# Carrying the third normalisation's mean and variance into the fourth instead of measuring them, with a new order of the work on every engine

## The chip, the cores and the metric

One Trainium2 chip, eight cores, one program on all of them with different data and no traffic between the cores. The metric is the device time of the slowest core in microseconds.

## The reference, cut to what matters

`x` is 128 graphs of 128 nodes with 256 features, in float32. Four layers follow one another, each with a residual and a normalisation over the 256 features of a node:

```python
def _layernorm(x, axis=-1, eps=1e-05):
    m = jnp.mean(x, axis=axis, keepdims=True)
    v = jnp.var(x, axis=axis, keepdims=True)
    return (x - m) / jnp.sqrt(v + eps)

x = _layernorm(x + L0(x))   # A: masked attention, 8 heads, projection, a normalisation inside
x = _layernorm(x + L1(x))   # B: attention with biases and an additive mask
x = _layernorm(x + L2(x))   # C: graph convolution: norm_adj @ (x @ weight) + bias
x = _layernorm(x + L3(x))   # D: with W1 = W2 = adj
# L3: A = W1 x; C = W2 x + b; out = max over nodes m of relu(A[m] + (C - A)[n])
```

In the last layer W1 and W2 are the same matrix, so `C - A` is the bias b of a row, and L3 gives one number per row: relu(max over the row of `adj @ x`, plus b). A number that is the same along a row drops out of the last normalisation but for its rounding. The rows that D normalises are therefore the output rows of C plus a constant each, and C's output has, by its own normalisation, mean (m - m) * rstd and variance v * rstd * rstd, where m, v and rstd are C's.

## The kernel before

Each core has 16 graphs in 8 pairs. A *unit* is one attention on one pair: `("A", p)` or `("B", p)`. The 16 units are numbered u = 0 to 15: 0, 1, 2 are A; then B and A alternate from u = 3 (B, pair 0) to u = 13 (B, pair 5); 14 and 15 are B (pairs 6 and 7). The work of layers C and D on a pair goes by the number of its B unit. The last unit is done in two parts, one graph each, from its attention values on.

Every engine has its own program, written out as a list of calls: a beginning, a function `step(u)` run for u = 3 to 13, and an end. Nothing is scheduled at run time; each call waits on semaphores and is executed in the order of the list, so a call that waits holds up all behind it on its engine. In short:

- TensorE (PE): `project`, `project_v` (12 matmuls each, weights split in a high and a low part), `score_mask` and `score` (32 small matmuls on four row groups), `probs_transpose(u, n)` for the four quarters n of the probabilities, `values` (32 small matmuls), `output`, `mix` and `convolve` (layer C), `pool_product` (layer D), and at the end some `keep_warm` products on zeros.
- ScalarE (ACT): `exps` (one exponential per head, reading the scores in PSUM), copies of PSUM to SBUF (`save_q`, `save_k`, `save_v`, `save_probs`, `heads_hi`, `mix_hi`), `seed_scores`, which writes the mask into score banks 2 and 3, `pool_rectify`, and `result_by_scalar`, the last normalisation of units 13, 14 and of the first part of 15.
- VectorE (DVE): `row_max` (four per unit), `invert`, the low parts of splits, the residual additions `add_resid`, `statistics(s, u)` for the normalisations s = I (inside A), A, B, C, D, the normalisations `normalise_*`, `pool_terms` (row maximum of the product with adj), `pool_centre`, `normalise_d`.
- GpSimd (POOL): `scale_probs` (probabilities by the inverse sums), residuals with bias, and `inverse_root(s, u)`, which raises variance plus eps to the power -0.5.

`statistics` is for each graph a `bn_stats` over 256 elements (L1164), then `bn_aggr` (L1168), then a sum of variance and eps (L1174) that releases `inverse_root`. For D it reads `x_in_D`, the output of `normalise_c` (L1183). `pool_centre` (L1281, or L1275 and L1278) needs D's mean and the rectified maximum; `normalise_d` needs `pool_centre` and `rstd_D`. Layer C's own mean, variance and rstd have one buffer each, D's have two. The four score banks are used by every unit in turn; the other four PSUM banks are a ring.

Three things tie the units together: `score_mask(u + 1)` and the seeds wait for `invert(u, 1)`, which waits for all exponentials of u; `score(u + 1, 0)` waits for both seeds; and `values(u, part)` waits for the copies of the transposed quarters and of v.

Of the kernel before, what the change touches and what calls it, by code (L numbers as in the profile page):

```python
# [25 lines left out]
ALU = mybir.AluOpType  # L26
# [4 lines left out]
P = 128  # L31
D = 256
# [32 lines left out]
def gnn_kernel(nc, a, out, batches):  # L65
# [20 lines left out]
    with ExitStack() as ctx:  # L86
# [73 lines left out]
        stats = {s: sb(f"stats_{s}", [P, NB, 6]) for s in norm_of}  # L160
        mean_var_n = {s: [sb(f"mean_var_{s}{n}", [P, NB, 3]) for n in range(2 if s == "D" else 1)] for s in norm_of}
        var_eps_n = {s: [sb(f"var_eps_{s}{n}", [P, NB]) for n in range(2 if s == "D" else 1)] for s in norm_of}
        rstd_n = {s: [sb(f"rstd_{s}{n}", [P, NB]) for n in range(2 if s == "D" else 1)] for s in norm_of}
# [40 lines left out]
        stats_ready = {s: sem(f"stats_ready_{s}") for s in norm_of}  # L204
# [136 lines left out]
        def _(pe):  # L341
# [253 lines left out]
            project_v(0)  # L595
            project(1, 0, "q")
            probs_transpose(0, 0)
            probs_transpose(0, 1)
            score_mask(1)
            score(1, 0)  # L600
            score(1, 2)
            score(1, 1)
# [7 lines left out]
            project(2, 0, "q")  # L610
            probs_transpose(1, 1)
            probs_transpose(1, 0)
            project_v(1)
            score_mask(2)
            score(2, 0)
            score(2, 2)
            score(2, 1)
            score(2, 3)
            probs_transpose(1, 3)
            probs_transpose(1, 2)  # L620
            transpose_input(3)
            project_v(2)
            values(1)
            project(3, 0, "q")
            output(1)
            transpose_graph()
            project(3, 1, "k")

            def step(u):
                if is_unit(u, "B"): project_v(u)  # L630
                if is_unit(u, "B"): score_mask(u)
                if is_unit(u - 5, "B"): pool_product(u - 5)
                if is_unit(u + 1, "B"): transpose_input(u + 1)
                if is_unit(u - 1, "B"): probs_transpose(u - 1, 1)
                if is_unit(u - 1, "A"): probs_transpose(u - 1, 0)
                if is_unit(u - 1, "A"): probs_transpose(u - 1, 2)
                if is_unit(u - 1, "A"): probs_transpose(u - 1, 1)
                if is_unit(u, "B"): score(u, 0)
                if is_unit(u, "A"): score_mask(u)
                if is_unit(u, "B"): score(u, 1)  # L640
                if is_unit(u - 1, "B"): probs_transpose(u - 1, 0)
                if is_unit(u, "A"): score(u, 0)
                if is_unit(u, "B"): score(u, 2)
                if is_unit(u, "B"): score(u, 3)
                if is_unit(u - 1, "A"): probs_transpose(u - 1, 3)
                if is_unit(u, "A"): score(u, 1)
                if is_unit(u, "A"): score(u, 2)
                if is_unit(u, "A"): score(u, 3)
                if is_unit(u - 1, "A"): values(u - 1)
                if is_unit(u - 1, "B"): probs_transpose(u - 1, 2)  # L650
                if is_unit(u - 2, "B"): mix(u - 2)
                if is_unit(u - 1, "B"): probs_transpose(u - 1, 3)
                if is_unit(u, "A"): project_v(u)
                if is_unit(u - 3, "B"): convolve(u - 3)
                if is_unit(u + 1, "A"): project(u + 1, 0, "q")
                if is_unit(u - 1, "B"): values(u - 1)
                if is_unit(u - 1, "A"): output(u - 1)
                if is_unit(u + 1, "B"): project(u + 1, 0, "q")
                if is_unit(u + 1, "B"): project(u + 1, 1, "k")
                if is_unit(u - 1, "B"): output(u - 1)  # L660
                if is_unit(u + 1, "A"): project(u + 1, 1, "k")

            for u in steps:
                step(u)

            convolve(last_unit - 4)
            probs_transpose(last_unit - 2, 0)
            score_mask(last_unit - 1)
            probs_transpose(last_unit - 2, 1)
# [968 lines left out]
```

## Time and profile before

| what | us |
|---|---|
| median of three runs | 223.0 (222.69 to 245.55) |
| the profiled execution | 222.66 |
| its span, slowest core | 220.9 (cores 220.0 to 220.9) |
| busy: PE, ACT, DVE, POOL | 212.7, 196.2, 179.2, 146.0 |
| granted TensorE clock | full on all cores throughout |

The span runs from the first to the last instruction of a core. The profiled execution took 1.8 us more than its span and 0.3 us less than the median.

### The profile page before, as it was taken

To read this page: it belongs to the slowest core of one execution; us is meant where nothing else is said; L and a number is where in the kernel's file an instruction comes from. 1 tells how busy PE (TensorE), PEld (TensorE's weight loads), DVE (VectorE), ACT (ScalarE), POOL (GpSimd) and SP (SyncE) were. 2 spreads that over 40 slices of the span, in tenths; PEclk is the share of its full clock that TensorE was granted. 3 is DMA by queue.
4 is the path that set the end of the run, shared out by engine and by line. 5 is a ranking of instruction groups with operands and counts; after the bars stand their busy time and mean duration, and the time that the engine had idled before them with its cause. 6 is when DMAs were issued, how large, how long until landed. Compare 5 with 4: busy or idle time off the path is not lost.

```text
span 220.9 us, 6445 instructions; the slowest of 8 cores (220.0 to 220.9 us)
## 1 busy us (share of the span) xinstructions
PE 212.7 (96%) x2319; PEld 183.0 (83%) x2319; DVE 179.2 (81%) x495; ACT 196.2 (89%) x748; POOL 146.0 (66%) x161
## 2 busy tenths in 40 slices
PE   7888999999999999999999999999999999999994
PEld 3676888979898989988998999898998988798751
DVE  1361797899987779787988799887999988988995
ACT  4289999999999999899999999999999989995363
POOL 3047778465958585669578685879586746888741
PEclk9999999999999999999999999999999999999999
DMA  7991340101100201010101000100001000002012
GB/s 168 280 300 52 83 109 3 49 3 49 25 27 3 47 9 43 4 47 3 47 3 49 3 3 1 50 0 4 0 3 47 1 3 0 4 0 98 0 53 95
DMA packets 5072, 9.80 MB, mean 44 GB/s; under 512 B 560, under 2 KB 944, under 8 KB 5040
## 3 DMA queue, kind: packets, MB, share of 16 engines
q1 hardware_dynamic: 5040, 9.38, 14.7%
q8 instruction: 19, 0.31, 0.6%
q14 instruction: 13, 0.11, 0.2%
HBM read 7.28 MB, written 2.10 MB: 42 GB/s over the span
## 4 chain that ended last, share of the span: by engine, by line
PE 58%; ACT 27%; DVE 7%; issue 3%; DMA 3%; POOL 1%; SPq 1%; DVEq 0%
ACT probs L831 13%; PE ring L412 13%; PE ring L490 10%; PE ring L465 8%; PE ring L428 7%; PE scores L455 6%; ACT pT L845 5%; PE ring L478 5%; PE ring L552 3%; DMA stage_A<-in_w_A 3%; PE scores L441 2%; ACT scores L841 1%; ACT v L820 1%; ACT oT_hi L853 1%; DVE x_in_D L1183 1%
## 5 line engine op out<-in xcount | busy, mean ns | idle before, releaser
L1500 POOL TENSOR_TENSOR probs<-probs,inv_denom 128x512 f32<-128x512 f32 x64 | 66.7, 1056 | 42.2 <-DVE inv_denom L1130 42.2
L831 ACT ACTIVATE probs<-scores,neg_max 128x128 f32<-128x128 f32 x256 | 89.1, 494 | 0.7 <-DVE neg_max L1125 0.6
L831 ACT ACTIVATION_READ_ACCUMULATOR probs<-scores,neg_max 128x1 f32 x256 | 71.4, 304 | 0.0
L1125 DVE TENSOR_REDUCE neg_max<-scores 128x4 f32<-128x512 f32 x64 | 39.9, 684 | 5.0 <-PE scores L455 4.9
L845 ACT COPY pT<-ring 128x512 f32<-128x512 f32 x64 | 37.9, 681 | 3.9 <-PE ring L465 3.8
L465 PE MATMUL ring<-ident,probs 128*128 128x128 f32 x256 | 35.4, 276 | 1.5 <-POOL probs L1500 1.5
L465 PEld LDWEIGHTS ring<-ident,probs 128*128 128x128 f32 x256 | 28.7, 141 | 6.1 <-issue 1.8
L455 PE MATMUL scores<-kT,qT 32*128 32x128 f32 x512 | 20.9, 286 | 0.1
L455 PEld LDWEIGHTS scores<-kT,qT 32*128 32x128 f32 x512 | 17.7, 186 | 3.9 <-issue 2.9
L478 PE MATMUL ring<-pT,v 128*32 128x128 f32 x512 | 18.9, 278 | 0.1
L1464 POOL TENSOR_TENSOR xT_lo<-x_turned,xT_hi 128x512 fp32r<-128x512 f32 x8 | 10.2, 1273 | 12.0 <-ACT xT_hi L792 12.0
L478 PEld LDWEIGHTS ring<-pT,v 128*32 128x32 f32 x512 | 12.3, 109 | 4.8 <-ACT pT L845 2.0
L1130 DVE RECIPROCAL inv_denom<-scores 128x8 f32<-128x8 f32 x32 | 6.6, 205 | 10.5 <-ACT probs L831 10.3
L1469 POOL TENSOR_TENSOR resid_C<-x_in_C,later_rows 128x512 f32<-128x512 f32 (+1 forms) x9 | 10.4, 1154 | 7.0 <-DVE x_in_C L1183 7.0
L412 PE MATMUL ring<-xT_hi,w_hi_A 128*128 128x256 f32 x64 | 13.5, 292 | 0.6 <-ACT w_hi_A L783 0.6
L412 PE MATMUL ring<-xT_lo,w_hi_A 128*128 128x256 f32 x64 | 13.0, 284 | 0.6 <-POOL xT_lo L1464 0.6
L412 PE MATMUL ring<-xT_hi,w_hi_B 128*128 128x256 f32 x64 | 13.5, 292 | 0.1
L820 ACT COPY v<-ring 128x512 f32<-128x512 f32 x16 | 11.2, 700 | 2.4 <-PE ring L428 2.3
L412 PE MATMUL ring<-xT_hi,w_lo_A 128*128 128x256 f32 x64 | 12.9, 283 | 0.0
L412 PE MATMUL ring<-xT_lo,w_hi_B 128*128 128x256 f32 x64 | 12.7, 279 | 0.0
L412 PE MATMUL ring<-xT_hi,w_lo_B 128*128 128x256 f32 x64 | 12.7, 279 | 0.0
L1136 DVE TENSOR_TENSOR oT_lo<-ring,oT_hi 128x512 fp32r<-128x512 f32 x14 | 9.6, 686 | 2.9 <-ACT oT_hi L853 2.9
(167 smaller groups left out, 587.7 us busy)
## 6 DMA issues: line engine op xcount, KB each, us to landing
x_turned<-in_x_turned SPq DMA_DIRECT2D x8, 256.0 KB, 3.9
x_in_A<-in_x SPq DMA_DIRECT2D x8, 256.0 KB, 3.7
out<-result SPq DMA_DIRECT2D x7, 256.0 KB, 2.1
stage_A<-in_w_A SPq DMA_DIRECT2D x4, 256.0 KB, 5.8
stage_B<-in_w_B SPq DMA_DIRECT2D x2, 512.0 KB, 8.8
later_rows<-in_later_rows SPq DMA_DIRECT2D x1, 388.0 KB, 10.2
first_rows<-in_first_rows SPq DMA_DIRECT2D x1, 256.0 KB, 6.8
stage_conv<-in_w_conv SPq DMA_DIRECT2D x1, 256.0 KB, 10.1
```

The source lines that it names most:

```text
L412: last = mm(to[:, oc * NB * P:(oc + 1) * NB * P], w[:, c, cols], x[:, c, :], start=(n == 0), stop=(n == len(terms) - 1))
L428: last = mm(to[:, b * D:(b + 1) * D], x[:, c, b * P:(b + 1) * P], w[:, c, 2 * D:3 * D], start=(n == 0), stop=(n == len(terms) - 1))
L455: last = mm(scores[g][:, at:at + P], qT[u % 2][rows, c, b, :], kT[u % 2][rows, c, b, :], start=False, stop=end, skip_group_check=u > 0 and ...
L465: last = tr(to[:, g * P:(g + 1) * P], probs[u % 2][:, b, c * GROUPS + g, :], ident[:])
L478: last = mm(to[g * HD:(g + 1) * HD, at:at + P], v[u % 2][:, b, h * HD:(h + 1) * HD], pT[u % 2][:, b, c, g * P:(g + 1) * P], start=True, st ...
L490: last = mm(to[:, b * D:(b + 1) * D], x[:, c, b, :], w[:, c, :], start=(n == 0), stop=(n == len(terms) - 1))
L820: nc.scalar.copy(flat(v[u % 2]), bank("v", u)[:]).then_inc(emptied_sem("v", u), 1)
L831: last = nc.scalar.activation(probs[s][:, b, h, :], scores[g][:, slot * P:(slot + 1) * P], ACT.Exp, bias=neg_max[s][:, g, slot:slot + 1], ...
L845: nc.scalar.copy(pT[u % 2][:, n // FC, n % FC, :], bank(f"pT{n}", u)[:]).then_inc(emptied_sem(f"pT{n}", u), 1)
L1125: nc.vector.tensor_reduce(neg_max[u % 2][:, g, :], scores[g][:].rearrange("p (n k) -> p n k", k=P), AX_X, ALU.max, negate=True).then_inc(m ...
L1469: tt(resid(s, p)[:, of], x_in(s, p)[:, of], everywhere(bias)[:, of], ALU.add).then_inc(resid_ready[s], 1)
L1500: tt(probs_, probs_, by, ALU.mult).then_inc(probs_ready[b * FC + c], 1)
```

## The change

1. `statistics("D", ...)` is gone, with its tile `stats_D` and its semaphore. In its place `carry_statistics(u)` computes D's mean as (m - m) * rstd and D's variance as v * rstd * rstd from C's, one small instruction each per graph, and then the same sum with eps. It waits for `rstd_ready["C"]` where `statistics("D")` waited for `normed["C"]`.
2. Mean, variance and rstd of C get a second buffer. `statistics("C", p)` waits for `mean_ready["D"]` of pair p - 2.
3. The lists of all four engines are in a new order. The calls are the same but for D's statistics.

```diff
-        mean_var_n = {s: [... for n in range(2 if s == "D" else 1)] for s in norm_of}
+        mean_var_n = {s: [... for n in range(2 if s in "CD" else 1)] for s in norm_of}
...
+                if p >= 2 and s == "C":
+                    dve.wait_ge(mean_ready["D"], p - 1)
...
+            def carry_statistics(u, part=0):
+
+                p, of = units[u][1], span(u, part)
+                dve.wait_ge(rstd_ready["C"], p + 1 + part)
+                if p >= 2:
+                    dve.wait_ge(*result_done(p - 2))
+                for b in graphs(u, part):
+                    mean, var, root = mean_var("C", p)[:, b, 0:1], mean_var("C", p)[:, b, 1:2], rstd("C", p)[:, b:b + 1]
+                    stt(out=mean_var("D", p)[:, b, 0:1], in0=mean, scalar=mean, in1=root, op0=ALU.subtract, op1=ALU.mult)
+                    last = stt(out=mean_var("D", p)[:, b, 1:2], in0=var, scalar=root, in1=root, op0=ALU.mult, op1=ALU.mult)
+                last.then_inc(mean_ready["D"], 1)
+                dve.wait_ge(mean_ready["D"], p + 1 + part)
+                nc.vector.tensor_reduce(var_eps("D", p)[:, of], mean_var("D", p)[:, of, 1:3], AX_X, ALU.add
+                                        ).then_inc(var_ready["D"], 1)
```

The orders, expanded for one pair of steps (u = 9 is B, u = 10 is A; u = 11 and 12 and so on are the same), before and after:

```
PE before, 9:  project_v(9) score_mask(9) pT(8,0) pT(8,2) pT(8,1) score(9,0..3) pT(8,3) values(8) mix(7) q(10) output(8) k(10)
PE after,  9:  pT(8,1) score_mask(9) project_v(9) pT(8,0) pT(8,2) pT(8,3) score(9,0..3) values(8) mix(7) q(10) output(8) k(10)
PE before, 10: pool(5) turn(11) pT(9,1) score_mask(10) pT(9,0) score(10,0..3) pT(9,2) pT(9,3) project_v(10) convolve(7) values(9) q(11) k(11) output(9)
PE after,  10: pool(5) turn(11) pT(9,0) score_mask(10) pT(9,1) score(10,0..3) pT(9,3) pT(9,2) project_v(10) values(9) convolve(7) q(11) k(11) output(9)

DVE before, 9: invert(8,1) add_resid B(7) stat B(7) normalise_d(3) normalise_c(5) normalise_b(7) row_max(9) x4 heads_lo(8) stat D(5) invert(9,0)
DVE after,  9: stat C(5) add_resid B(7) stat B(7) normalise_c(5) normalise_d(3) normalise_b(7) row_max(9) x4 carry(5) heads_lo(8) invert(9,0)
DVE before, 10: mix_lo(7) project_done(8) invert(9,1) stat I(8) pool_terms(5) input_lo(11) row_max(10) x4 norm_inside(8) add_resid C(7) invert(10,0) stat A(8) stat C(7) heads_lo(9) pool_centre(5) normalise_a(8)
DVE after,  10: mix_lo(7) project_done(8) invert(9,1) pool_terms(5) stat I(8) input_lo(11) row_max(10) x4 pool_centre(5) norm_inside(8) invert(10,0) stat A(8) add_resid C(7) heads_lo(9) normalise_a(8) invert(10,1)

POOL before, 9: scale(8,1,1) root B(7) residual_c(7) input_lo(10) pool_lo(5) scale(9,0,1) scale(9,0,0)
POOL after,  9: scale(8,0,0) scale(8,1,0) root C(5) scale(8,1,1) root B(7) input_lo(10) pool_lo(5) scale(9,0,0) scale(9,0,1)
```

ACT's steady order is nearly the same list, cut at another place, with seed 3 and the copy of v behind one more copy of a transposed quarter, and `pool_rectify` one step earlier.

In the end part, DVE after C's statistics of 13: before `normalise_d(11)`, statistics B(15); after `pool_terms(11) normalise_d(9) pool_centre(11)`, statistics B(15), `normalise_c(13) carry(13) normalise_b(15)`, `add_resid C(14)`, `normalise_d(11)`, statistics C(14). PE:

```diff
             values(last_unit - 1)
-            pool_product(last_unit - 4)
             mix(last_unit - 2)
             output(last_unit - 1)
             project_v(last_unit)
+            convolve(last_unit - 2)
             probs_transpose(last_unit, 0)
-            convolve(last_unit - 2)
             probs_transpose(last_unit, 1)
+            pool_product(last_unit - 4)
+            values(last_unit)
             mix(last_unit - 1)
-            values(last_unit)
             output(last_unit)
...
             convolve(last_unit)
+            pool_product(last_unit - 1)
+            mix(last_unit, 1)
             keep_warm(1)
-            mix(last_unit, 1)
-            pool_product(last_unit - 1)
             convolve(last_unit, 1)
```

The last eight calls of DVE keep their order, with `carry_statistics` where `statistics("D")` stood.

## Rows read from the trace of the kernel before

**Rows 1.** The page: busy time of each engine (first rows of its part 1).

```profile
PE 212.7 (96%) x2319; PEld 183.0 (83%) x2319; DVE 179.2 (81%) x495; ACT 196.2 (89%) x748; POOL 146.0 (66%) x161
```

**Rows 2.** Busy time by stretches: PE, PEld, DVE, ACT, POOL, clock, DMA.

```profile
0.00:20.00 20.00, 16.47 (x121) 11.46 (x121) 7.27 (x14) 12.40 (x45) 7.17 (x19) 1.00 0.77 221
20.00:78.00 58.00, 57.36 (x672) 50.49 (x670) 46.68 (x114) 57.50 (x227) 38.80 (x38) 1.00 0.15 38
78.00:174.00 96.00, 95.73 (x1136) 87.42 (x1137) 85.29 (x238) 91.83 (x361) 70.73 (x71) 1.00 0.06 18
...
186.00:203.00 17.00, 16.91 (x179) 14.32 (x178) 15.16 (x48) 14.90 (x58) 13.75 (x15) 1.00 0.05 18
203.00:218.70 15.70, 14.37 (x79) 9.06 (x77) 14.52 (x54) 8.57 (x20) 8.86 (x13) 1.00 0.15 56
```

**Rows 3.** The chain that ended last, in the steady stretch: start, us, what.

```profile
103.48 1.38 PE scores L455 x32
...
108.62 1.01 PE ring L478 x32
...
117.24 1.10 PE scores L455 x32
118.34 0.59 PE ring L465 x4
118.93 1.16 PE ring L478 x32
...
126.33 0.44 PE ring L465 x4
```

**Rows 4.** Timeline of ACT, steady stretch: start, us, operation, idle before and releaser.

```profile
115.52 0.59 ACT L820 COPY v<-ring 128x512 f32<-128x512 f32 x1 [0.52 <-PE ring L428]
...
119.47 0.41 ACT L831 ACTIVATE probs<-scores,neg_max 128x128 f32<-128x128 f32 x1
...
126.56 1.25 ACT L841 CAST scores<-mask_A 128x512 f32<-128x512 bf16 x2
```

**Rows 5.** Timeline of DVE at the end: D's statistics of units 14 and 15.

```profile
202.89 0.43 DVE L1164 BATCH_NORM_STATS2 stats_B<-scores 128x6 f32<-128x256 f32 x1 [0.74 <-PE scores L515]
...
211.40 0.75 DVE L1164 BATCH_NORM_STATS2 stats_D<-x_in_D 128x6 f32<-128x256 f32 x2
...
212.55 0.69 DVE L1263 TENSOR_REDUCE pool_max<-ring 128x2 f32<-128x512 f32 x1
...
214.65 0.43 DVE L1164 BATCH_NORM_STATS2 stats_D<-x_in_D 128x6 f32<-128x256 f32 x1
...
215.40 0.42 DVE L1263 TENSOR_REDUCE pool_max<-ring 128x1 f32<-128x256 f32 x1
```

**Rows 6.** DVE: the small operations, by tile (min/median/max ns).

```profile
L1281 DVE SCALAR_TENSOR_TENSOR centre_D<-mean_var_D,pool_relu x11: 209/213/491, 112.7 to 218.0; 128x1 f32<-128x1 f32 x11
```

**Rows 7.** Timeline of DVE, steady stretch: such a pair.

```profile
112.66 0.34 DVE L1281 SCALAR_TENSOR_TENSOR centre_D<-mean_var_D,pool_relu 128x1 f32<-128x1 f32 x2
```

**Rows 8.** DVE: the result of unit 11, ahead of the last stretch.

```profile
201.33 0.81 DVE L1183 TENSOR_SCALAR result<-x_in_D,centre_D,rstd_D 128x256 f32<-128x256 f32 x2
```

**Rows 9.** Timeline at the end, PE and ACT.

```profile
201.16 0.70 PE L510 MATMUL scores<-resid_B,ident 128*128 128x256 f32 x2
201.29 0.37 ACT L850 COPY oT_plain<-ring 128x256 f32<-128x256 f32 x1 [1.11 <-PE ring L478]
...
211.33 1.02 PE L578 MATMUL ring<-x_in_D,adj_T 128*128 128x512 f32 x2
```

**Rows 10.** Timeline of PE's weight loads at the change to the value products.

```profile
118.86 0.59 PEld L478 LDWEIGHTS ring<-pT,v 128*32 128x32 f32 x24 [0.17 <-issue]
```

**Rows 11.** Timeline of DVE, steady stretch.

```profile
113.57 0.20 DVE L1130 RECIPROCAL inv_denom<-scores 128x8 f32<-128x8 f32 x1
114.11 0.69 DVE L1196 TENSOR_TENSOR z_B<-ring,resid_B 128x512 f32<-128x512 f32 x1 [0.34 <-PE ring L490]
...
118.40 2.48 DVE L1125 TENSOR_REDUCE neg_max<-scores 128x4 f32<-128x512 f32 x4
121.45 0.69 DVE L1136 TENSOR_TENSOR oT_lo<-ring,oT_hi 128x512 fp32r<-128x512 f32 x1 [0.57 <-ACT oT_hi L853]
```

**Rows 12.** Timeline of POOL, steady stretch.

```profile
114.84 0.69 POOL L1512 TENSOR_TENSOR rstd_C<-var_eps_C,minus_half 128x2 f32<-128x2 f32 x1
115.49 1.04 POOL L1500 TENSOR_TENSOR probs<-probs,inv_denom 128x512 f32<-128x512 f32 x1
```

More of the change, by code:

```diff
@@ L600, in _ @@
             score(1, 0)
+            score(1, 1)
             score(1, 2)
-            score(1, 1)
             score(1, 3)
@@ L649, in step @@
+                if is_unit(u - 1, "B"): probs_transpose(u - 1, 2)
+                if is_unit(u, "B"): score(u, 2)
+                if is_unit(u, "A"): project_v(u)
+                if is_unit(u - 1, "B"): values(u - 1)
+                if is_unit(u, "B"): score(u, 3)
                 if is_unit(u - 1, "A"): values(u - 1)
-                if is_unit(u - 1, "B"): probs_transpose(u - 1, 2)
+                if is_unit(u - 3, "B"): convolve(u - 3)
                 if is_unit(u - 2, "B"): mix(u - 2)
-                if is_unit(u - 1, "B"): probs_transpose(u - 1, 3)
@@ L675, in _ @@
             probs_transpose(last_unit - 2, 3)
+            pool_product(9)
             values(last_unit - 2)
@@ L1328, in _ @@
             split_weights(BLOCKS_A + 2, BLOCKS_A + 3)
-            save_graph()
+            invert(2, 1)
             def step(u):
-                if is_unit(u - 1, "A"): invert(u - 1, 1)
+                if u == 4: split_weights(BLOCKS_A + 3, BLOCKS_A + 4)
+                if is_unit(u - 4, "B"): statistics("C", u - 4)
+                if is_unit(u - 2, "B"): add_resid("B", "proj", u - 2)
                 if is_unit(u - 3, "B"): mix_lo(u - 3)
                 if is_unit(u - 2, "A"): project_done(u - 2)
-                if is_unit(u - 2, "B"): add_resid("B", "proj", u - 2)
@@ L1351, in step @@
+                if is_unit(u - 6, "B"): normalise_d(u - 6)
+                if is_unit(u, "A"): invert(u, 0)
+                if is_unit(u - 2, "A"): statistics("A", u - 2)
+                if is_unit(u - 2, "B"): normalise_b(u - 2)
                 if is_unit(u, "B"): row_max(u, 1)
                 if is_unit(u, "B"): row_max(u, 2)
+                if is_unit(u, "B"): row_max(u, 3)
                 if is_unit(u, "B"): row_max(u, 0)
-                if is_unit(u, "B"): row_max(u, 3)
-                if is_unit(u, "A"): invert(u, 0)
@@ L1356, in step @@
-                if is_unit(u - 2, "A"): statistics("A", u - 2)
-                if u == 5: split_weights(BLOCKS_B, BLOCKS_B + 1)
+                if is_unit(u - 3, "B"): add_resid("C", "conv", u - 3)
+                if is_unit(u - 4, "B"): carry_statistics(u - 4)
+                if is_unit(u - 1, "B"): heads_lo(u - 1)
+                if is_unit(u - 2, "A"): normalise_a(u - 2)
                 if is_unit(u - 1, "A"): heads_lo(u - 1)
-                if is_unit(u - 3, "B"): statistics("C", u - 3)
@@ L1360, in step @@
-                if is_unit(u - 4, "B"): statistics("D", u - 4)
                 if is_unit(u, "B"): invert(u, 0)
-                if is_unit(u - 1, "B"): heads_lo(u - 1)
-                if is_unit(u - 5, "B"): pool_centre(u - 5)
-                if is_unit(u - 2, "A"): normalise_a(u - 2)
+                if is_unit(u, "A"): invert(u, 1)
             for u in steps:
                 step(u)
+            mix_lo(last_unit - 4)
             project_done(last_unit - 3)
-            mix_lo(last_unit - 4)
```

318 lines of the change are left out of this document (152 added, 166 removed).

## The prediction

> **What bounds the kernel now.** I read the busy shares first, then the same by stretches, then the chain of work that ended last, and only then the timelines. PE is busy 96% of the span, ACT 89%, DVE 81% [rows 1]. By stretches this becomes three kernels [rows 2]. From 0 to 78 us ACT has the least idle time once the loads are in (57.50 of 58 us). From 78 to 174 us PE is busy 95.7 of 96 us and the chain runs through PE alone. In the last 15.7 us DVE is busy 14.52, and the chain steps from one DVE instruction to the next. So D's statistics lie on the path only in the last 16 us; in the steady stretch DVE has 85.3 of 96 us, and what it is spared there is idle time.
>
> PE's full share hides small waits, since a matmul that stalls counts as busy. The chain shows them [rows 3]: the 32 score products of an A unit take 1.38 us, those of a B unit 1.10; four transposes take 0.59 where others take 0.44; the value products 1.16 against 1.01. That is 0.28 + 0.15 + 0.15 = 0.58 us of waiting in each pair of steps, 24.2 us long. The 0.28 is PE waiting for ACT's second seed, which ends only at 127.81 [rows 4]: ACT is the second engine on the loop. That loop is: PE's scores of 10 to v of 11, then ACT from v of 11 (it waits 0.52 us for it, [rows 4]) to the seeds of 12, then PE again.
>
> **The change, part by part.** *D's statistics in the last stretch.* For unit 14 they take from 211.40 to the next instruction at 212.55, 1.15 us; for one part of unit 15 from 214.65 to 215.40, 0.75 us [rows 5]. There are two of each kind in the stretch (13 and 14; 15 twice): 2 x 1.15 + 2 x 0.75 = 3.80. In their place come four or two small operations. The nearest row is L1281, also a small operation with a per-row scalar: 213 ns, a pair in 0.34, so each further one starts 0.13 us later [rows 6, 7]. Four take 0.21 + 3 x 0.13 = 0.60, with 0.13 for the wait and the head of the sum 0.73; two take 0.47. New cost 2 x 0.73 + 2 x 0.47 = 2.40; saved 1.40. Bounds: without overlap, at the same 213 ns, four take 0.98 and two 0.56, 3.08 in all, saved 0.7. At L1281's longest, 491 ns [rows 6], they would cost more than what they replace (4 x 0.49 = 1.96 against 1.15). I take 1.40, as the pair is the form that the carry has: independent operations back to back.
>
> The Trainium skill, "VectorE: DVE Perf Modes", section "The TRN2 errata", speaks against this edit: an operation from SBUF pays a fixed cost, so many small ones are a bad exchange for one large. By its fixed term of about 150 cycles at 0.96 GHz each of four would be an estimated 0.16 us, 0.64 us in all before the sum, close to the value taken. The trace agrees in part: L1281 is far longer than its one element, but a pair costs less than two.
>
> *What moves into that stretch.* `normalise_d(11)` ran at 201.33, in front of a wait of 0.74 us for PE [rows 5, 8]; it is now behind `add_resid C(14)`, inside DVE's dense stretch. As a pair in the line it costs about 0.70 (0.81 less the overlap with its neighbour). If PE is waited for there, nothing: 0 to +0.8. I take +0.70.
>
> *`pool_product(14)` ahead of `mix(15, 1)` on PE.* It takes 1.02 us [rows 9] and is now in front of the product on which the last part's chain hangs. Before it came behind it but in front of `convolve(15, 1)`, which waited for it. So most is only exchanged: 0 to +0.7, taken +0.3, since the copy of the mixed rows now follows the pool product instead of running under it.
>
> *Ahead of the last stretch.* `values(15)` now comes before `mix(14)`, so that the copy to `oT_plain` (0.37 us, for which PE waits now, [rows 9]) lies under the mix. The two identity products take 0.70 there, and 0.4 without the wait. The fourth transpose of 14 comes before the scores of 15, and the value products need not wait for its copy, 0.15 us in [rows 3], more where ACT is late, as it is there. Together 0.3 + 0.2 = 0.5 saved, bounds 0 to 0.9.
>
> *The steady stretch.* The new B step has all four transposes ahead of the scores and the values right behind them. This takes away the wait for the fourth copy (0.15) and one change between full and small products (0.15). But the loop with ACT stays, and now goes through the row maximum. The scores of 11 end one transpose of 0.44 us later: 117.24 + 1.10 + 0.44 = 118.78 [rows 3]. DVE starts 0.06 us behind them and has the first maximum 0.65 us later, at 119.49; the first exponential is now at 119.47 [rows 4]. ACT's dense work from there to the seeds is unchanged, so a pair of steps stays as long as it is: I take 0. Bounds: 0.1 longer per pair where ACT finds a maximum late, or all of the 0.58 of waiting gone; over four pairs +0.4 to -2.3.
>
> The Trainium skill, "TensorEngine Tiling (Array Packing)", "Key Properties", says that a change of tiling mode drains TensorE. The trace agrees: the weight loads sit idle for 0.17 us at the change to the value products, with nothing to wait for [rows 10]. By that rule alone the gain would be one drain per pair of steps, about 0.6 us over four pairs.
>
> *Waits that the change adds.* `statistics C` moves from the A step to the head of the next step. DVE now waits 0.34 us for PE before `z_B` [rows 11], and `invert(10, 1)` moves ahead of it, so the same set of work ends where it ended. `carry(5)` falls into the 0.57 us in which DVE waited for `oT_hi` [rows 11]; behind it are `heads_lo` and `invert`, late by 0.2 at most. `statistics C`'s wait on the carry of two pairs before is met by a whole pair of steps. On POOL the root of C stands before `scale_probs(10, 1, 1)` as before [rows 12], but its statistics come later on DVE and the transpose that needs the scale comes earlier on PE. The exponentials of 10 end at about 113.1, `invert` takes 0.2 and C's statistics 1.1, which gives 114.4; root 0.66, scale 1.04: 116.1. PE asks after `output(9)`, at 114.0 + 0.44 + 0.45 + 1.41 + 2 x 0.44 = 117.2. The root is hidden by 1.0 us.
>
> *The beginning.* The masks are made after the second split of weights, ready 0.2 us before PE asks; `transpose_graph` is ahead of `project(3, q)` and may cost PE 0.3 us, where ACT is the bound. I take 0. Both ends are small waits of that kind: -0.5, as the copies of q and k of 3 no longer follow each other and ACT's wait between them can go; +0.7, if ACT waits for the graph's transpose and the masks are late too. No DMA moves, but the store of 11, some 5 us later and not the last.
>
> **Sum.** Against the profiled execution, 222.66: -1.40 + 0.70 + 0.30 - 0.50 + 0 + 0 = -0.90, so 221.8. The median lies 0.34 above it: 223.0 - 0.9 = 222.1.
>
> **The rivals.** *The last stretch gives nothing.* The moved result and the pool product take back what the carry saves, because PE, not DVE, is late at the two products of the last part. For it: PE's idle 15.70 - 14.37 = 1.33 us of the last stretch [rows 2] lie at such hand-overs, each a place where it waits for DVE's row and DVE soon for it. With half of the 0.5 ahead of it lost too, the time is 223.0 to 223.5.
>
> *The small operations cost as much as the statistics.* If each takes its full 213 ns and the wait behind it 0.13, four cost 0.98, and somewhat longer ones (up to 0.49 each) the 1.15 that they replace. Saved 0 to 0.7 instead of 1.40: 222.8 to 223.5. Against it: the median of eleven is 213 ns [rows 6]. The page named above would have it at 0.64 us for four.
>
> *All of the waiting in the steady stretch goes.* If ACT's idle 0.52 us at v goes too, the loop is no bound and PE runs at 24.2 - 0.58 = 23.6 us per pair: -2.3 instead of 0, which gives 222.1 - 2.3 = 219.8. Against it: PE now asks for v after a transpose and the mask, so ACT waits at least as long.
>
> *Slower: the root of C stops PE.* POOL takes `scale(10, 1, 1)` only when DVE has finished C's statistics. The margin is 1.0 us (above). If DVE ends them later than 115.4 on this clock, PE stands in front of all four transposes' last, and with it the scores and ACT. Each microsecond past that point costs one in each of five B steps: 1.2 us late gives 222.1 + 6 = 228.1, 0.4 late 224.1. Before, the transpose that needs it came after the scores, 1.1 us later.
>
> **How the numbers follow.** Forecast (221.2 to 222.9) 0.50; nothing in the last stretch 0.18; small operations dear 0.07; the steady waits gone, in full or in part (219.3 to 221.2), 0.13; the root of C 0.12. A measurement of this kernel can tell about 2% from no change, 4.5 us: under 218.5 or over 227.5. Faster than that needs the full steady gain and the full 1.4 with nothing taken back and something in the beginning: 0.03. Slower needs the last rival beyond 1.1 us: 0.05. Within: 0.92. The range 219.8 to 224.2 leaves out a third of the steady case and three quarters of the last, together about 0.13, and a little more for the beginning's bounds.
>
> **What would show it.** Right, if in the profile after no `stats_D` rows appear, the carry takes 0.7 us for a full pair, DVE remains the chain of the last 16 us, the pair of steps stays at 24.1 to 24.3 us, and the statistics of B for 15 start about half a microsecond earlier than 202.89. Wrong, if PE waits for POOL's `probs` in the B steps, if the carry takes over 1 us, if the last part's convolution ends later against the start of the stretch by more than what DVE was spared, or if ACT's wait at v grows beyond 1 us.

## The result, and the profile after

| | before | after |
|---|---|---|
| median of 20 runs each, us | 222.61 | 222.06 |
| ratio, 95% interval | | 0.9977 [0.9966, 0.9987] |
| the profiled execution | 222.66 | 222.87 |
| spans of its cores | 220.0 to 220.9 | 218.7 to 220.0 |

The change gains half a microsecond (0.2%), within what the prediction called no change (2%). The two profiled executions alone would not show it: the one after took 0.2 us more than the one before. The same kernel in a later session gave 222.66 against 222.82, ratio 0.9990 [0.9971, 1.0009]. Runs of 243 to 246 us occur with either kernel and are left out of every ratio. The forecast of 222.1 was the median of three runs, 223.0, less 0.9; twenty runs put the start at 222.61, so the step is 0.5 and not 0.9. The hit in the absolute number owes 0.4 to that, which is luck.

For parts of this size one core's span is no ruler, as starts differ by some 0.4 us between cores. So I cut every profiled execution at starts of DVE instructions that all versions have, and took the mean over its eight cores (standard deviation among them: 0.15 or less; in the first column 0.2 to 0.5, in the fourth of e12 0.5). Columns: up to the statistics A that stand in step 8 (those of unit 6); on to the ones in step 12 (of unit 10), which is two pairs of steps; on to statistics B of 15; on to statistics C of the second part of 15; on to the end of the last result. Where an expectation names statistics A of 8 or of 12, these cuts are meant. Medians are from different sessions; the ratio compares each with the kernel before of its own session.

| kernel | to A, step 8 | to A, step 12 | to B(15) | to C(15,1) | to the end | median us | ratio to before |
|---|---|---|---|---|---|---|---|
| before | 109.31 | 48.38 | 44.68 | 10.99 | 4.79 | | |
| after | 109.08 | 48.23 | 44.63 | 10.77 | 4.44 | 222.06 | 0.9977 |
| e1 carry only | 109.11 | 48.37 | 44.74 | 10.75 | 4.47 | 222.00 | 0.9979 |
| e2 order only | 108.99 | 48.37 | 45.21 | 12.14 | 4.79 | 224.57 | 1.0098 |
| e3 result back | 109.13 | 48.30 | 45.63 | 10.51 | 4.44 | 222.91 | 1.0012 |
| e4 pool product back | 109.17 | 48.29 | 44.62 | 10.99 | 4.47 | 222.55 | 1.0005 |
| e6 result by ScalarE | 109.27 | 48.24 | 44.62 | 10.65 | 4.48 | 222.36 | 0.9978 |
| e7 result back, POOL moved | 109.31 | 48.24 | 44.73 | 12.41 | 4.43 | 224.15 | 1.0061 |
| e8 measured up to 11 | 109.15 | 48.34 | 45.19 | 10.77 | 4.43 | 223.03 | 1.0002 |
| e9 values back | 109.19 | 48.28 | 45.20 | 10.75 | 4.44 | 222.54 | 1.0005 |
| e10 C late by one round | 108.96 | 50.04 | 45.14 | 11.01 | 4.44 | 225.53 | (one run) |
| e11 C late by two rounds | 111.40 | 53.16 | 45.76 | 11.14 | 4.43 | 230.62 | (one run) |
| e12 carry doubled | 109.25 | 48.53 | 45.33 | 13.84 | 4.73 | 226.75 | 1.0186 |

From step 8 to the end the change gives 108.84 - 108.07 = 0.77 us: 0.15 in the steady stretch, 0.05 ahead of the last stretch, 0.22 and 0.35 in it. The 0.15 is rather 0.1: seven profiles with this steady code (after, e3 to e7, e9) have 48.23 to 48.30, the two with the old one 48.37 and 48.38.

The device time gained less than that. What an execution takes beyond the span of its slowest core is 1.8 us in the mean for the kernel before (68 runs) and 1.85 for e1, but 2.06 for the kernel after and 1.98 to 2.35 for all others with the new order. So e1 has the same device time as the kernel after, although it is 0.27 us behind it by the columns. What the extra 0.2 us are is not shown.

The busy shares and stretches, which answer to [rows 1, 2]; the last two stretches are cut 0.3 us earlier than there, as statistics B of 15 come that much earlier on the core shown:

```profile
PE 211.2 (96%) x2319; PEld 183.0 (83%) x2319; DVE 176.1 (80%) x495; ACT 196.3 (89%) x748; POOL 147.4 (67%) x162
```

```profile
78.00:174.00 96.00, 95.76 (x1139) 88.28 (x1140) 85.17 (x237) 91.92 (x361) 70.30 (x71) 1.00 0.06 18
...
202.70:218.00 15.30, 14.38 (x79) 9.07 (x77) 14.01 (x56) 8.33 (x20) 8.70 (x13) 1.00 0.19 70
```

The steady stretch is as it was. The chain of the kernel after, steady stretch, against [rows 3]:

```profile
103.52 1.39 PE scores L455 x32
...
116.30 1.31 PE ring L465 x12
117.61 1.10 PE scores L455 x32
118.72 1.01 PE ring L478 x32
...
122.23 1.60 PE ring L490 x12
```

The 0.59 for the fourth transpose and the 1.16 for the value products are gone (now in the 1.31 of twelve, and 1.01). The 0.28 in the scores of A is there still, and PE now stands 0.19 at the output products (1.60, where it was 1.41). So PE's waits moved and the pair of steps kept its length; that the loop with ACT sets the pace is borne out by e10 below.

The end of the kernel after, timeline of DVE, against [rows 5, 8]:

```profile
202.59 0.43 DVE L1160 BATCH_NORM_STATS2 stats_B<-scores 128x6 f32<-128x256 f32 x1 [0.65 <-PE scores L515]
...
204.04 0.21 DVE L1180 SCALAR_TENSOR_TENSOR mean_var_D<-mean_var_C,rstd_C 128x1 f32<-128x1 f32 x1
204.17 0.21 DVE L1181 SCALAR_TENSOR_TENSOR mean_var_D<-mean_var_C,rstd_C 128x1 f32<-128x1 f32 x1
204.30 0.21 DVE L1180 SCALAR_TENSOR_TENSOR mean_var_D<-mean_var_C,rstd_C 128x1 f32<-128x1 f32 x1
204.43 0.21 DVE L1181 SCALAR_TENSOR_TENSOR mean_var_D<-mean_var_C,rstd_C 128x1 f32<-128x1 f32 x1
204.68 0.16 DVE L1184 TENSOR_REDUCE var_eps_D<-mean_var_D 128x2 f32<-128x4 f32 x1
204.79 0.54 DVE L1194 TENSOR_SCALAR x_in_C<-scores,mean_var_B,rstd_B 128x256 f32<-128x256 f32 x1
...
205.85 0.76 DVE L1194 TENSOR_SCALAR result<-x_in_D,centre_D,rstd_D 128x256 f32<-128x256 f32 x2
206.53 0.74 DVE L1160 BATCH_NORM_STATS2 stats_C<-z_C 128x6 f32<-128x256 f32 x2
```

The costs of DVE are as forecast: a full pair's carry takes from 204.04 to 204.79, 0.75 us; the other three, read the same way, 0.72, 0.47 and 0.50; in all 2.44 (forecast 2.40). The result in line takes 0.68, from 205.85 to 206.53 (forecast 0.70). What was not forecast is who holds the path. In the chain of the kernel before, every piece that the view lists from 202.89 to 216.29 is DVE's or its issue. In the chain after:

```profile
198.21 0.52 ACT v L821
198.86 0.47 PE ring L583
...
207.66 0.70 DVE pool_max L1274
208.39 0.12 ACT pool_relu L884
...
208.59 0.36 ACT mixT_plain L864
...
209.00 1.13 PE scores L515 x4
...
210.16 1.13 PE ring L578 x2
211.28 0.44 PE ring L552 x4
...
211.94 0.43 PE scores L510 x2
212.38 0.96 PE scores L515 x4
...
213.36 0.44 DVE stats_C L1160
```

From 209.00 to 213.34 PE leads, and the carry of 14 at 211.24 lies beside it. Ahead of the last stretch the chain is ACT's from 168.31 to 198.73, all but 2.8 us, where the one of the kernel before has gone over to PE at 192.41.

### The profile page after: what moved, and what is told of

It reads as the page before. It is cut to its first block, busy times and chain, and to the rows that moved or that the text cites. A ratio compares the mean times of both kernels' runs of the same rounds, so it can differ in the third digit from the quotient of the medians.

```text
span 220.0 us, 6446 instructions; the slowest of 8 cores (218.7 to 220.0 us)
## 1 busy us (share of the span) xinstructions
PE 211.2 (96%) x2319; PEld 183.0 (83%) x2319; DVE 176.1 (80%) x495; ACT 196.3 (89%) x748; POOL 147.4 (67%) x162
## 4 chain that ended last, share of the span: by engine, by line
PE 56%; ACT 22%; DVE 11%; POOL 3%; issue 3%; DMA 2%; SPq 1%; ACTq 0%; DVEq 0%; POOLq 0%
ACT probs L832 13%; PE ring L412 12%; PE ring L490 9%; PE ring L465 9%; PE scores L455 7%; PE ring L428 6%; PE ring L478 4%; DVE neg_max L1125 3%; PE scores L441 3%; DMA stage_A<-in_w_A 2%; ACT pT L846 2%; PE ring L552 2%; POOL probs L1513 2%; PE scores L515 1%; PE ring L390 1%
## 5 line engine op out<-in xcount | busy, mean ns | idle before, releaser
L832 ACT ACTIVATE probs<-scores,neg_max 128x128 f32<-128x128 f32 x256 | 88.2, 491 | 2.4 <-DVE neg_max L1125 2.2
L846 ACT COPY pT<-ring 128x512 f32<-128x512 f32 x64 | 39.4, 688 | 3.6 <-PE ring L465 3.6
L478 PE MATMUL ring<-pT,v 128*32 128x128 f32 x512 | 18.3, 277 | 0.6 <-ACT pT L846 0.5
L842 ACT CAST scores<-mask_B 128x512 f32<-128x512 bf16 x16 | 13.0, 838 | 0.0
L412 PE MATMUL ring<-xT_hi,w_hi_B 128*128 128x256 f32 x64 | 12.9, 282 | 0.0
```

The lines of the kernel that those rows point to most:

```text
L412: last = mm(to[:, oc * NB * P:(oc + 1) * NB * P], w[:, c, cols], x[:, c, :], start=(n == 0), stop=(n == len(terms) - 1))
L478: last = mm(to[g * HD:(g + 1) * HD, at:at + P], v[u % 2][:, b, h * HD:(h + 1) * HD], pT[u % 2][:, b, c, g * P:(g + 1) * P], start=True, st ...
L832: last = nc.scalar.activation(probs[s][:, b, h, :], scores[g][:, slot * P:(slot + 1) * P], ACT.Exp, bias=neg_max[s][:, g, slot:slot + 1], ...
L842: nc.scalar.copy(scores[g][:], mask[units[u][0]][:].rearrange("p a b -> p (a b)")).then_inc(seeded[g], 1)
L846: nc.scalar.copy(pT[u % 2][:, n // FC, n % FC, :], bank(f"pT{n}", u)[:]).then_inc(emptied_sem(f"pT{n}", u), 1)
```

## The experiments

Theory P, the prediction: DVE is the chain of the last stretch, a microsecond spared or added there counts in full, and the order costs and gains what its parts say. Rival Q: the stretch is shared, and what DVE is spared turns in part into waits for PE. A second rival, R, came up on the way: what a move does depends on what POOL runs beside it.

**e1, carry only.** The kernel before with statistics D replaced by `carry_statistics` at the same places, and C's second buffers.

```diff
-                if is_unit(...): statistics("D", ...)
+                if is_unit(...): carry_statistics(...)
```

> The carry in the old order: every list of calls as before, with carry_statistics where statistics D stood. Theory (the gain is D's statistics in the last 16 us, the steady stretch gives nothing, the moved result of unit 11 costs 0.7 us): the kernel before less about 1.25 us, 221.3 to 221.5, faster than the changed kernel; the pair of steps stays at 24.2 us. Rival (the order makes the gain, the small operations cost as much as the statistics): as before, 222.6. Rival (the root of C waits less on VectorE in the steady stretch and that gives something too): below 221.0.

Measured 222.00, ratio 0.9979 [0.9970, 0.9987]: slower than theory P's 221.3 to 221.5, and the whole of what the change gives in time, without the new order. The last stretch gives 0.56 us of the 1.40. The timeline of DVE shows two waits for PE behind the two full carries, 0.54 of the 0.84 us that are missing, so Q holds here:

```profile
204.84 0.16 DVE L1185 TENSOR_REDUCE var_eps_D<-mean_var_D 128x2 f32<-128x4 f32 x1
205.36 0.69 DVE L1208 TENSOR_TENSOR z_C<-ring,resid_C 128x512 f32<-128x512 f32 x1 [0.36 <-PE ring L500]
...
212.15 0.69 DVE L1275 TENSOR_REDUCE pool_max<-ring 128x2 f32<-128x512 f32 x1 [0.18 <-PE ring L578]
```

**e2, order only.** The kernel after with D measured again (and C's single buffers).

```diff
-                if is_unit(...): carry_statistics(...)
+                if is_unit(...): statistics("D", ...)
```

> The new order with D's statistics measured as before, bn_stats and bn_aggr where the carry stands. Theory: the changed kernel plus about 1.25 us, 223.2 to 223.4, slower than before by 0.3%, with all of it in the last 16 us. Rival (the order makes the gain): 222.1.

Measured 224.57, ratio 1.0098 [1.0082, 1.0114]: the order alone costs 2.1 us against the kernel before, where 0.6 to 0.8 was expected. With the carry it costs nothing, but e1 shows no gain in time from it either. Against the kernel before, 1.15 of it is lost from B(15) to C(15,1), and the result of 11 explains it, 0.70 by being in the line and 0.46 by being held there (timeline of DVE and POOL):

```profile
206.65 1.22 DVE L1183 TENSOR_SCALAR result<-x_in_D,centre_D,rstd_D 128x256 f32<-128x256 f32 x2
206.99 0.73 POOL L1471 TENSOR_TENSOR resid_C<-x_in_C,later_rows 128x256 f32<-128x256 f32 x1
```

Another 0.58 (45.21 against 44.63) is lost ahead of B(15); e8 looks for it.

**e3, result back.** The kernel after with the result of 11 ahead of statistics B of 15, as before.

```diff
             pool_centre(last_unit - 4)
+            normalise_d(last_unit - 4)
             statistics("B", last_unit)
...
-            normalise_d(last_unit - 4)
```

> The changed kernel with one line moved: normalise_d of unit 11 in front of statistics B of unit 15, where VectorE waits 0.65 us for TensorE. Theory (the last stretch is bound by VectorE's own instructions): 0.6 us less than the changed kernel, 221.4 to 221.6. Rival (the hand-overs with TensorE bound it, what VectorE is spared there becomes a wait): as the changed kernel, 222.1.

Measured 222.91, ratio 1.0012 [1.0001, 1.0022]: worse than the kernel after, where 0.6 less was expected. From B(15) on it gains 0.26, but B(15) comes 1.0 later. Timeline of DVE and POOL:

```profile
202.15 1.63 DVE L1194 TENSOR_SCALAR result<-x_in_D,centre_D,rstd_D 128x256 f32<-128x256 f32 x2
203.71 0.42 DVE L1160 BATCH_NORM_STATS2 stats_B<-scores 128x6 f32<-128x256 f32 x1
...
202.04 1.27 POOL L1482 TENSOR_TENSOR resid_C<-x_in_C,later_rows 128x512 f32<-128x512 f32 x1
```

POOL ends at 203.31 and the pair of results 0.47 later, as if the first had only begun then. This is R.

**e4, pool product back.** The kernel after with `pool_product(14)` behind `mix(15, 1)` again; the `keep_warm` product goes back ahead of both, as in the kernel before.

```diff
+            keep_warm(1)
+            mix(last_unit, 1)
             pool_product(last_unit - 1)
-            mix(last_unit, 1)
-            keep_warm(1)
```

> The changed kernel with pool_product of 14 behind mix(15, 1) again, as before. The prediction's step (that exchange costs 0.3 us): 221.8. What the trace after suggests (statistics C of the last part starts right behind VectorE's own work, TensorE is ready): as the changed kernel, 222.1.

Measured 222.55, ratio 1.0005 [0.9996, 1.0013]; the stretch to C(15,1) takes 10.99, 0.22 more. So the new place gains (the two moves were not tried apart). In e4, DVE waits 0.18 us for the pool product behind the shorter carry, as in e1:

```profile
212.60 0.69 DVE L1274 TENSOR_REDUCE pool_max<-ring 128x2 f32<-128x512 f32 x1 [0.18 <-PE ring L578]
```

**e5, the kernel after again**, beside the next three.

> The changed kernel itself, to have it on one chip with the next three. All theories: 0.9977 of before, 222.0; from the eighth unit's statistics A to the last result 108.1 us against 108.85 before.

Measured 222.66, ratio 0.9990 [0.9971, 1.0009]; every column of the table within 0.1 of the first profile.

**e6, result by ScalarE.** Unit 11's result by the two ScalarE passes, behind `heads_hi(15, 1)`.

```diff
-    BY_ACT = ((13, 0), (14, 0), (15, 0))
+    BY_ACT = ((11, 0), (13, 0), (14, 0), (15, 0))
...
+            result_by_scalar(last_unit - 4)
```

> The changed kernel with the result of unit 11 written by ScalarE, in its idle 2.2 us of the last stretch, not by VectorE. Theory after the first four runs (VectorE's list is dense there only while TensorE keeps ahead; then the products of the last part bound it): of VectorE's 0.7 us, 0.3 come off the time from the first statistics B of 15 to the end, as in the run with the result back, and no collision with GpSimd; 221.6 to 221.8. Rival (VectorE's instructions alone bound it): 0.7 off, 221.3.

Measured 222.36, ratio 0.9978 [0.9967, 0.9989]; the stretch takes 10.65 instead of 10.77. So 0.68 us taken out of DVE's line give 0.12, less than the 0.3 expected. The next entry of DVE waits for PE (0.21 us at statistics B of the second part of 15), and the path is then PE's. Q again.

**e7, result back, POOL apart.** e3, with POOL's residual of 14 behind the root of B(15), so that nothing long runs beside the results.

```diff
+            inverse_root("B", last_unit)
             residual_c(last_unit - 1)
-            inverse_root("B", last_unit)
```

> The result of 11 back in front of statistics B of 15, and GpSimd's residual C of 14 moved behind the root of B of 15, so that the two do not run at the same time. Theory (with the result back the pair took 1.63 us and not 0.73 because GpSimd was at that residual): the pair takes 0.75, statistics B of 15 starts at its old place, and if the later residual does not delay z_C of 14 by more than 0.3 the whole is at least as fast as the changed kernel, 221.6 to 222.2. Rival (the pair is slow at that place for another reason): still 1.6 us, 222.9.

Measured 224.15, ratio 1.0061 [1.0040, 1.0082], where 221.6 to 222.2 was expected. The results take 0.74 and B(15) is back at 44.73, as expected. But the residual now meets the carry (timeline of DVE and POOL, one core):

```profile
204.49 1.31 DVE L1181 SCALAR_TENSOR_TENSOR mean_var_D<-mean_var_C,rstd_C 128x1 f32<-128x1 f32 x1
205.72 1.30 DVE L1180 SCALAR_TENSOR_TENSOR mean_var_D<-mean_var_C,rstd_C 128x1 f32<-128x1 f32 x1
...
204.50 1.28 POOL L1482 TENSOR_TENSOR resid_C<-x_in_C,later_rows 128x512 f32<-128x512 f32 x1
205.75 1.27 POOL L1519 TENSOR_TENSOR pool_lo<-x_in_D,pool_hi 128x512 fp32r<-128x512 f32 x1
```

Two operations on one element per row take 1.3 us each and end within 0.03 us of the POOL operation beside them. The stretch to C(15,1) takes 1.9 us more than in e3, where the residual stood ahead of B's root.

**e8, measured up to 11.** The kernel after, with D measured for the pairs up to unit 11 and carried for 13 to 15.

```diff
-                if is_unit(u - 4, "B"): carry_statistics(u - 4)
+                if is_unit(u - 4, "B"): statistics("D", u - 4)
...
-            carry_statistics(last_unit - 4)
+            statistics("D", last_unit - 4)
```

> The changed kernel with D's statistics measured from the rows for the pairs up to unit 11 and carried for 13, 14 and 15. The prediction's step (in the steady stretch the carry gives nothing): as the changed kernel. What the run with the order alone showed (D's statistics of unit 9 stand before heads_lo and hold TensorE in the last steps): 0.5 us more than the changed kernel, between the statistics A of 12 and B of 15; 222.6.

Measured 223.03, ratio 1.0002 [0.9991, 1.0014]. Up to the cut in step 12 it costs 0.1 (48.34 against 48.23), then 0.56 to B(15), as expected. In the step of 13 the statistics of 9 stand ahead of `heads_lo(12)` (timeline of DVE, then of PE):

```profile
170.28 0.74 DVE L1165 BATCH_NORM_STATS2 stats_D<-x_in_D 128x6 f32<-128x256 f32 x2
...
171.41 0.68 DVE L1136 TENSOR_TENSOR oT_lo<-ring,oT_hi 128x512 fp32r<-128x512 f32 x1
```

```profile
172.15 0.50 PE L490 MATMUL ring<-w_hi_A,oT_lo 128*128 128x256 f32 x2 [0.40 <-DVE oT_lo L1136]
```

So with the new order what DVE is spared ahead of the last stretch does count, half a microsecond once; in the old order it does not (e1: 44.74 against 44.68).

**e9, values back.** The kernel after with `values(15)` behind `mix(14)` again.

```diff
-            values(last_unit)
             mix(last_unit - 1)
+            values(last_unit)
```

> The changed kernel with the value products of unit 15 behind the mix of unit 14 again. By the prediction's step ahead of the last stretch, B's statistics of 15 come 0.3 to 0.5 us later against the statistics A of 12, so the time is 0.3 to 0.5 above the changed kernel. By the rival, the mix only changes places with the wait for oT_plain, and the two identity products start when the mix ends either way: 0.1 to 0.2 later, and the time as that of the changed kernel within 0.2.

Measured 222.54, ratio 1.0005 [0.9993, 1.0018]; B(15) comes 0.57 later. That looks like the prediction's 0.5, but the trace splits it (timeline of DVE and POOL):

```profile
200.98 1.41 DVE L1292 SCALAR_TENSOR_TENSOR centre_D<-mean_var_D,pool_relu 128x1 f32<-128x1 f32 x2
202.31 0.42 DVE L1160 BATCH_NORM_STATS2 stats_B<-scores 128x6 f32<-128x256 f32 x1
...
201.11 1.27 POOL L1482 TENSOR_TENSOR resid_C<-x_in_C,later_rows 128x512 f32<-128x512 f32 x1
```

The pair of centres, 0.34 long in the kernel after, meets the residual and takes 1.41, and statistics B start behind it with no wait for PE. PE's products for them (L515) start at 200.80 on this core; in the kernels before and after statistics B start 1.17 and 1.06 us after those products do (200.93 to 202.10 and 201.53 to 202.59). So without the hold B(15) would be at 201.9 to 202.0: 0.3 to 0.4 of the 0.57 is the hold and about 0.2 the order of values and mix.

**e10 and e11, C late.** The kernel after with one and with two more rounds of `bn_stats` into an unused tile ahead of statistics C, for the units up to 9.

```diff
+                for b in (list(graphs(u, part)) * 1 if s == "C" and u <= 9 else []):
+                    nc.vector.bn_stats(spare[:, b, :], norm_row(s, p, b))
```

> The changed kernel with one more round of bn_stats into an unused tile ahead of statistics C, for the units up to 9: the root of C comes 0.66 us later (two more instructions, 0.33 us apart). By the prediction the margin is 1.0 us: two pairs of steps stay at 48.2 us. If the root already sets the pace, they take 1.3 us more.

> As the one before with two more rounds: the root of C comes 1.33 us later, 0.3 to 0.5 past the margin of 0.9 to 1.0 us. By the prediction's rival PE then stands before the last transposes and each step of that kind takes 0.3 to 0.5 more, so two pairs of steps take 48.8 to 49.2 us in place of 48.2, with PE waiting for POOL's probs in the trace. If the margin is not what it was worked out to be, or ACT takes up the wait, they stay at 48.2 to 48.3.

Two pairs of steps take 50.04 and 53.16 us, 1.8 and 4.9 more, where none (or 1.3) and 0.6 to 1.0 were expected (one execution of each). In e10 PE does not wait for `probs`: POOL's scale ends 0.7 us later than in the kernel after (116.81 against 116.10) and the twelve transposes take 1.47 in both timelines of PE. The 1.0 us of margin was right where it was looked for. But the three normalisations behind the statistics on DVE now reach into POOL's next operation (timelines of DVE and POOL of the kernel after, then of e10):

```profile
117.44 0.73 DVE L1194 TENSOR_SCALAR x_in_C<-z_B,mean_var_B,rstd_B 128x256 f32<-128x256 f32 x2
118.78 2.48 DVE L1125 TENSOR_REDUCE neg_max<-scores 128x4 f32<-128x512 f32 x4 [0.60 <-PE scores L455]
...
118.01 1.30 POOL L1477 TENSOR_TENSOR xT_lo<-x_turned,xT_hi 128x512 fp32r<-128x512 f32 x1 [0.77 <-ACT xT_hi L793]
```

```profile
118.15 1.70 DVE L1197 TENSOR_SCALAR x_in_C<-z_B,mean_var_B,rstd_B 128x256 f32<-128x256 f32 x2
119.77 0.68 DVE L1126 TENSOR_REDUCE neg_max<-scores 128x4 f32<-128x512 f32 x1
...
118.19 1.50 POOL L1480 TENSOR_TENSOR xT_lo<-x_turned,xT_hi 128x512 fp32r<-128x512 f32 x1 [0.24 <-ACT xT_hi L794]
```

The first row maximum starts 0.99 us later, and with it the first exponential (120.48, ACT idle 0.88 for it), and the pair of steps takes 0.9 us more: the loop through the row maximum and ACT is what holds its length. In e11 two of the three pairs are held (1.70 and 1.67 us), PE waits 0.34 us for `probs` and 1.16 for `x_in_C`, and a pair of steps takes 2.5 us more. The margin that counted was not POOL's 1.0 us but DVE's: the last pair starts 0.57 us ahead of `xT_lo` (117.44 against 118.01), and DVE waits 0.60 us for the scores behind it.

**e12, carry doubled.** Twice the small operations, the second set into an unused tile.

```diff
+                for b in graphs(u, part):
...
+                    stt(out=spare[:, b, 0:1], in0=mean, scalar=mean, in1=root, op0=ALU.subtract, op1=ALU.mult)
+                    last = stt(out=spare[:, b, 1:2], in0=var, scalar=root, in1=root, op0=ALU.mult, op1=ALU.mult)
```

> The changed kernel with twice the small operations in each carry (the second set goes to an unused tile). At 0.13 us apart four more take 0.52 us and two more 0.26. By the prediction (DVE is the chain of the last 16 us, one for one) the last stretch grows by 2 x 0.52 + 2 x 0.26 = 1.56 us, nothing elsewhere: the time is 1.5 above the changed kernel's. By the rival (the stretch is shared with PE, as the carry alone gave back only 0.56 of 1.40) it grows by 0.6 to 1.1. If the small operations cost their full length, 0.21 us each, it grows by 2.5.

Measured 226.75, ratio 1.0186 [1.0164, 1.0209]: more than any of the expectations. The last stretch grows by 3.07 + 0.29, but the 3.07 is a mean of two things. On three cores the stretch from B(15) to C(15,1) takes 13.26, 2.5 more than in the kernel after; on the other five 14.12 to 14.28. On those five TensorE's granted clock falls to its lower level, 1.2 of 2.4 GHz, for 3.4 us, just after PE sat idle for 1.7 us (on core 0 PE was idle for 1.72 us at the same place, and the clock stayed full). Here is core 3, by stretches, with the mean clock as the third figure from the end, and its timeline of PE; the same products take 1.13 us on core 0:

```profile
212.00:216.00 4.00, 4.00 (x11) 2.60 (x12) 3.66 (x18) 1.83 (x5) 2.15 (x4) 0.57 0.19 68
...
211.83 1.73 PE L516 MATMUL scores<-stage_conv,mixT_plain 128*128 128x256 f32 x4 [1.73 <-ACT mixT_plain L865]
```

In each of the four executions some core has a mean clock of 0.992, so up to 0.9 of the time's growth is the clock and not VectorE. In no other profiled execution does the clock fall before PE's last product. On a core with the full clock two times four more operations take 1.04, 0.13 us apart as forecast. The rest is R: the seventh of the eight meets `pool_lo`, and the result pair takes 1.14 for 0.76 (timeline of DVE and POOL, one core with the full clock).

```profile
204.88 0.22 DVE L1186 SCALAR_TENSOR_TENSOR spare<-mean_var_C,rstd_C 128x1 f32<-128x1 f32 x1
205.01 1.33 DVE L1185 SCALAR_TENSOR_TENSOR spare<-mean_var_C,rstd_C 128x1 f32<-128x1 f32 x1
...
205.04 1.28 POOL L1524 TENSOR_TENSOR pool_lo<-x_in_D,pool_hi 128x512 fp32r<-128x512 f32 x1 [0.64 <-ACT pool_hi L877]
```

1.04 + 1.12 + 0.38 = 2.54, against the 2.5 measured. In the kernel after, `pool_lo` starts at 204.85, just behind the last carry operation (204.43 to 204.64): that the carry is cheap there is by 0.2 us.

No version beat the kernel after; e1 and e6 are as fast.

## Why the prediction was right, and where it was not

Between the cuts the terms said -0.90 and -0.77 was measured. That is a near hit by luck: the gain ahead of the last stretch stayed away (0.45 missed), the steady stretch and the last one gave 0.15 and 0.17 more than forecast. The prediction numbers its steady rows two units too high (the scores at 117.24 are those of unit 9); as every pair of steps is alike, no term depends on it.

- *D's statistics in the last stretch, -1.40.* DVE is spared 3.80 - 2.44 = 1.36, as said. What it is worth to the time was mis-sized: e1 shows 0.56. The prediction named the place itself, PE's idle 1.33 us in [rows 2], as its first rival, and gave it 0.18; it should have been part of the forecast. Its bound for dear small operations rests on the 491 ns of [rows 6]; that row starts at 193.08, while GpSimd's `resid_B` runs to 193.56, and is one of the held ones of the last section, not the price of the instruction.
- *The result of 11, +0.70.* It takes 0.68 in DVE's line. Taking it out there gives only 0.12 (e6) or 0.26 (e3, from B(15) on), because PE is next. The claim that it was free at the old place holds for the old order, where it ran before POOL's residual; in the new order that place costs 1.0 (e3).
- *`pool_product(14)` ahead of `mix(15, 1)`, +0.30.* The sign was wrong: -0.22 (e4). The prediction asked what stands behind the product on PE and not who waits for it. With a carry of 0.72 us, DVE is back for the pool product 0.4 earlier than before.
- *Ahead of the last stretch, -0.50.* Net -0.05. Values ahead of mix is worth about 0.2 by itself (e9). The mix of 1.09 us now stands between the value products and the scores, where the wait for the copy was, and the pool product of 11 (0.7) stands ahead of the value products instead of ahead of `mix(13)`. What took the rest is read from the chains and was not tried: in the kernel after, the chain is ACT's up to the copy of v of 15 at 198.73, so what PE is spared before that would not show.
- *The steady stretch, 0.* Measured -0.1 to -0.15 over two pairs, the waits at the fourth transpose gone and new ones in their place. Right, and for the reason given, by e10. The Trainium skill, "TensorEngine Tiling (Array Packing)", section "Key Properties", has a drain at each change of tiling mode; with one change fewer per pair the forecast gave an estimated 0.6 us over four pairs by that rule alone. The columns show 0.2 to 0.3 over four, so at most half of that estimate is there.
- *Added waits.* "At most 0.2 late" for the carry of 5 ahead of `heads_lo` is right with the carry; e8 shows what was below it: with D measured, the same place costs half a microsecond at step 13. The statement that what DVE is spared in the steady stretch is idle time holds for the old order alone.
- *The root of C.* The margin on POOL was worked out rightly (scale ends at 116.10, forecast 116.1). But it was the wrong resource to look at: e10 costs 0.9 us per pair at 0.7 us of delay without using that margin up, and the price behind it is steeper than one for one.
- *The beginning, 0.* -0.23 with a spread of 0.3 to 0.4 among cores: not told apart from nothing.

In the last 15 us the terms said -0.40 and -0.57 was measured, by two errors that largely cancel: 0.4 us of the carry's 0.7 of net gain went into waits for PE, and the pool product gave 0.2 where it was to take 0.3. Of the signs that were to show it right, "DVE remains the chain of the last 16 us" failed, with PE on it for 4.3 us, and so did the half microsecond for statistics B of 15: from step 8 on they come 0.20 us earlier in the mean (another 0.23 lies in the first column, which tells nothing).

## What to carry to other kernels

Sparing the engine that the chain names was worth here only the distance to the next engine on it, 0.56 of 1.36 us; look for the places where that next engine idles, and count them against the gain in the forecast. When two engines meet at a buffer, ask of each moved instruction who waits for it at the new place, not only what it pushes back. Before moving a VectorE instruction that reads and writes SBUF, look at what GpSimd runs at the new place: in e7 that cost 1.9 us, more than any wait that the order was made for. And where an edit makes TensorE wait longer, look at its granted clock before the growth is put down to the edit itself.

## What the runs showed of the hardware

*A VectorE normalisation held by GpSimd.* A `tensor_scalar` with both rows in SBUF takes 0.73 us as a pair. Where the first of a pair starts while GpSimd runs one of its long operations over 512 elements (1.04 to 1.3 us), the pair ends 0.47 to 0.48 us after GpSimd does, as if it had begun only then: so, in the fourteen traces with eight cores each, in all 488 pairs of `x_in_B` that start at least 0.3 us before `scale_probs` ends, which take 1.08 to 1.44 us, and in all 96 pairs of `x_in_D` inside `residual_b`, which take 1.04 to 1.08. It was in the trace before too:

```profile
115.99 1.02 DVE L1183 TENSOR_SCALAR result<-x_in_D,centre_D,rstd_D 128x256 f32<-128x256 f32 x2
...
115.49 1.04 POOL L1500 TENSOR_TENSOR probs<-probs,inv_denom 128x512 f32<-128x512 f32 x1
```

Small operations on one element per row are held in the same way (0.21 becomes 1.31 in e7; the pair of centres, 0.34 long, takes 0.46 to 0.64 in all 238 cases that start at least 0.3 us before `residual_b` ends). Not held, in the same traces: `bn_stats` from SBUF, the row maxima, and operations that read PSUM (`z_C`, `oT_lo`). Nor is a pair held beside GpSimd's roots: `x_in_D` takes 0.72 to 0.74 us in all 152 pairs that start beside `rstd_B`, a GpSimd operation of 0.7 to 0.9 us on two elements per row.

The Trainium skill, "SBUF — State Buffer", section "Who interferes with whom", says that VectorE in a two-port mode, or with two inputs from SBUF, and GpSimd take a shared pair of ports in turns, and that the later one stands until the other's instruction is done. The traces agree for the long GpSimd operations, for the normalisations and for `bn_stats`, which is free. They do not agree beside the roots, where nothing stands still for 0.7 us; there the measurement decides.

*Small operations back to back* start 0.13 us apart whether they are two, four or eight, each 0.21 us long, so long as no long GpSimd operation runs beside them.
